# Column sums of two attention rows trade engines in a fused two-layer kernel

## The diff under test

GpSimd adds the columns of rows 0, 1, 3 and 4 instead of 0 to 3. VectorE adds those of row 2 instead of row 4, one addition in each of slots 20 to 24, between the weighted value and the expert scaling of the slot; before, it did its five additions in norm steps 0, 2 and 3. The waits of the row sums follow: the first now needs VectorE's row, and the fourth GpSimd's last row.

```diff
--- before.py
+++ after.py
@@ -50,7 +50,9 @@
 BY_POOL = list(range(1, OFFS, 2))
 BY_DVE = list(range(0, OFFS, 2))
 DVE_RING, POOL_RING = 4, 7
-POOL_ROWS = 4
+ROWS_POOL = [0, 1, 3, 4]
+ROW_DVE = 2
+POOL_ROWS = len(ROWS_POOL)
 DVE_ROWS = NB - POOL_ROWS
 
 BLK = 128
@@ -497,12 +499,13 @@
                     pl.tensor_tensor(rows(prod_p[:, n % POOL_RING, :]), rows(q[:]), head_shift(k_pad, SEQ[BY_POOL[n]]),
                                      ALU.mult).then_inc(S["prod_pool"], 1)
 
-            def column_sums(i, dy):
-
+            def column_sums(i, k):
+
+                dy = ROWS_POOL[k]
                 pl.wait_ge(S["ev_ready"], i * OFFS + NB * (dy + 1))
-                e, a, o = ev_row[dy], hs_a[:, dy % 2], hs[:, dy]
-                c = i * 5 * POOL_ROWS + 5 * dy
-                if dy >= 2:
+                e, a, o = ev_row[dy], hs_a[:, k % 2], hs[:, dy]
+                c = i * 5 * POOL_ROWS + 5 * k
+                if k >= 2:
                     pl.wait_ge(S["hsum_step"], c - 5)
                 pl.tensor_tensor(a[:, 0, :], e[:, 1, :], e[:, 2, :], ALU.add).then_inc(S["hsum_step"], 1)
                 pl.tensor_tensor(a[:, 1, :], e[:, 3, :], e[:, 4, :], ALU.add).then_inc(S["hsum_step"], 1)
@@ -523,8 +526,8 @@
                     pl.wait_ge(S["pre_bc"], m)
                     power("pre", rs0[:], var0[:], m)
                 if main:
-                    for dy in range(1, POOL_ROWS):
-                        column_sums(i, dy)
+                    for k in range(1, POOL_ROWS):
+                        column_sums(i, k)
                 if front:
                     if main:
                         pl.wait_ge(S["vsum_step"], 5 * i + 3)
@@ -1175,7 +1178,7 @@
 
             def dve_column_sums(i, n):
 
-                dy = NB - 1
+                dy = ROW_DVE
                 e, o, c = ev_row[dy], hs[:, dy], 5 * i
                 if n == 0:
                     ve.wait_ge(S["ev_ready"], i * OFFS + NB * (dy + 1))
@@ -1197,17 +1200,18 @@
 
                 c = 5 * i
                 if n == 0:
-                    ve.wait_ge(S["hsum_step"], i * 5 * POOL_ROWS + 5 * KW)
+                    ve.wait_ge(S["hsum_step"], i * 5 * POOL_ROWS + 10)
+                    ve.wait_ge(S["hsum_dve"], 5 * DVE_ROWS * (i + 1))
                     ve.tensor_tensor(vs[:, 0], hs[:, 1], hs[:, 2], ALU.add).then_inc(S["vsum_step"], 1)
                 if n == 1:
                     ve.wait_ge(S["vsum_step"], c + 1)
                     ve.tensor_tensor(win[:, 0], hs[:, 0], vs[:, 0], ALU.add).then_inc(S["vsum_step"], 1)
                 if n == 2:
-                    ve.wait_ge(S["hsum_step"], (i + 1) * 5 * POOL_ROWS)
+                    ve.wait_ge(S["hsum_step"], i * 5 * POOL_ROWS + 15)
                     ve.wait_ge(S["vsum_step"], c + 1)
                     ve.tensor_tensor(win[:, 1], hs[:, 3], vs[:, 0], ALU.add).then_inc(S["vsum_step"], 1)
                 if n == 3:
-                    ve.wait_ge(S["hsum_dve"], 5 * DVE_ROWS * (i + 1))
+                    ve.wait_ge(S["hsum_step"], (i + 1) * 5 * POOL_ROWS)
                     ve.tensor_tensor(vs[:, 1], hs[:, 3], hs[:, 4], ALU.add).then_inc(S["vsum_step"], 1)
                 if n == 4:
                     ve.wait_ge(S["vsum_step"], c + 4)
@@ -1321,6 +1325,8 @@
                             ve.wait_ge(S["hsum_step"], i * 5 * POOL_ROWS + 10)
                         ve.tensor_tensor(rows(ev_row[dy][:, o % NB, :]), rows(psE[:, o % 4, :]), head_shift(v_pad, o), ALU.mult)\
                             .then_inc(S["ev_ready"], 1)
+                        if s in XG and XG.index(s) in (1, 2, 3, 4, 5):
+                            dve_column_sums(i, XG.index(s) - 1)
                     if NORM <= s < NORM + WINS:
                         n = s - NORM
                         if main:
@@ -1333,14 +1339,6 @@
                             products(m, GROUPS[n])
                         if main and n in (0, 4, 5):
                             row_sums(i, (0, 4, 5).index(n) + 2)
-                        if main and n == 0:
-                            dve_column_sums(i, 0)
-                        if main and n == 2:
-                            dve_column_sums(i, 1)
-                            dve_column_sums(i, 2)
-                        if main and n == 3:
-                            dve_column_sums(i, 3)
-                            dve_column_sums(i, 4)
                         if main and n == 6:
                             vary_part(i, 0)
                         if main and n == 8:
```

## What the kernel has to compute

```python
# layer 0
patches = stack([x[:, :, i:i+Ho, j:j+Wo] for i in range(3) for j in range(3)])   # windows of 9 pixels
q, k, v = layernorm(patches) @ w_qkv.T
o = softmax(q k^T * hd**-0.5) v                     # per window and head
o = layernorm(o @ w_proj.T + b_proj)
x = x + overlap_add(o)                              # nine windows reach a pixel
t = t + sum_k top_p[k] * (layernorm(t) @ expert_w[top_i[k]] + expert_b)
# layer 1
x = x + conv_over_channels(layernorm(x)); t = t + recurrence(batchnorm(layernorm(t) @ W.T))
```

## The kernel as it stood

| | before |
|---|---|
| time, median of 3 (lowest to highest) | 8272.67 us (8271.38 to 8275.65) |
| profiled execution: time, span | 8269.63 us, 8267.9 us |
| PE busy | 7317.4 us, 89% |
| DVE busy | 4762.0 us, 58% |
| POOL busy | 3624.7 us, 44% |
| ACT busy | 2333.0 us, 28% |
| a round in the steady loop (first `ev` at 2017.09 us to the next at 2109.23 us) | 92.14 us |

### Profiler output for the unedited kernel

The page is one execution under the profiler, slowest core; times in us unless marked ns, Lnnn a source line. Parts: engine busy times, 40 slices in busy tenths (PEclk is TensorE's granted clock), DMA queues, the critical chain, the costliest instruction groups (busy, mean ns, idle before and its releaser), DMA issues.

```text
span 8267.9 us, 171358 instructions
## 1 busy us (share of the span) xinstructions
PE 7317.4 (89%) x61900; PEld 3632.4 (44%) x62605; DVE 4762.0 (58%) x8044; ACT 2333.0 (28%) x6594; POOL 3624.7 (44%) x2669
## 2 busy tenths in 40 slices
PE   6888888888888888888888888888889999999998
PEld 3444444444444444444444444444444444444444
DVE  5777777777777777777777877787600000000000
ACT  1222222222222222222222222222223333333333
POOL 4555655565656565656555655665400000000000
PEclk8999999999999999999999999999999999999999
DMA  0000000000000000000000000000000000000000
GB/s 14 12 12 17 12 12 12 17 12 12 12 17 12 12 12 16 13 12 12 16 13 12 12 16 13 12 12 16 9 23 23 23 23 23 23 23 23 23 23 18
DMA packets 149313, 128.85 MB, mean 16 GB/s; under 512 B 16024, under 2 KB 116512, under 8 KB 149280
## 3 DMA queue, kind: packets, MB, share of 16 engines
q1 hardware_dynamic: 149280, 128.43, 5.1%
HBM read 78.07 MB, written 50.33 MB: 16 GB/s over the span
## 4 chain that ended last, share of the span: by engine, by line
PE 39%; issue 33%; POOL 13%; DVE 10%; DMA 2%; ACT 2%; DVEq 0%; POOLq 0%; SPq 0%; ACTq 0%
POOL prod_p L497 10%; PE ps L552 7%; PE ps L766 5%; PE ps L717 4%; PE ps L835 3%; PE ps L803 2%; PE ps L639 2%; POOL rs L485 2%; DMA out<-hs 2%; PE ps L558 2%; DVE win L1204 1%; DVE win L1208 1%; POOL hs L364 1%; DVE win L1174 1%; PE ps L593 1%
## 5 line engine op out<-in xcount | busy, mean ns | idle before, releaser
L497 POOL TENSOR_TENSOR prod_p<-q,k_pad 128x512 f32<-128x512 f32 x768 | 1130.6, 1507 | 558.9 <-DVE win L1208 550.3
L336 PE MATMUL ps<-spread,ident_b 128*128 128x512 bf16 x3415 | 1329.2, 390 | 0.2 <-issue 0.2
L294 DVE TENSOR_SCALAR ps<-hs,tiny 128x256 f32<-128x256 f32 x128 | 94.0, 735 | 2117.0 <-ACT hs L348 2112.0
L328 PE MATMUL ps<-hs,v_rec 128*32 128x8 f32 x32768 | 1019.0, 187 | 213.4 <-ACT hs L348 208.3
L348 ACT ACTIVATE hs<-ps 128x8 f32<-128x8 f32 x4096 | 725.3, 177 | 1521.2 <-PE ps L328 1521.2
L328 PEld LDWEIGHTS ps<-hs,v_rec 128*32 128x32 f32 x32768 | 646.0, 108 | 1114.5 <-ACT hs L348 1114.1
L364 POOL TENSOR_TENSOR hs<-hs 128x256 f32<-128x256 f32 x128 | 109.4, 855 | 2136.5 <-ACT hs L348 2136.5
L485 POOL TENSOR_TENSOR rs<-var,minus_half 128x4 f32<-128x4 f32 (+1 forms) x256 | 373.2, 1458 | 1357.2 <-DVE var L1059 1319.2
L1322 DVE TENSOR_TENSOR ev<-ps,v_pad 128x512 f32<-128x512 f32 x1280 | 859.3, 685 | 147.8 <-PE ps L717 139.6
L717 PE MATMUL ps<-eT,spread 120*128 120x512 bf16 x2752 | 733.5, 380 | 129.8 <-DVE ev L1322 106.9
L538 POOL TENSOR_TENSOR rsy<-vary,minus_half 128x16 f32<-128x16 f32 (+1 forms) x192 | 433.3, 2268 | 557.3 <-DVE vary L1158 557.3
(11 more groups left out here) (217 smaller groups left out, 11568.6 us busy)
## 6 DMA issues: line engine op xcount, KB each, us to landing
xh<-x_halo SPq DMA_DIRECT2D x64, 384.0 KB, 3.3
xres<-x_halo SPq DMA_DIRECT2D x64, 256.0 KB, 3.4
xb_scratch<-xb SPq DMA_DIRECT2D x64, 256.0 KB, 3.6
wx_scratch<-wx SPq DMA_DIRECT2D x64, 256.0 KB, 2.0
hs<-wx_scratch SPq DMA_DIRECT2D x32, 512.0 KB, 3.9
hs<-xb_scratch SPq DMA_DIRECT2D x32, 512.0 KB, 4.2
out<-hs SPq DMA_DIRECT2D x32, 512.0 KB, 5.0
ok<-valid SPq DMA_DIRECT2D x64, 20.0 KB, 1.7
```

The costliest lines, as they stand in the source:

```text
L328: m = pe.matmul(psZ[32 * g:32 * g + 32, h, IMGS * j:IMGS * (j + 1)], v_rec[:, 32 * g:32 * g + 32], prev, start=False, stop=True, skip_grou ...
L336: pe.matmul(ps[:, 7, :], ident_b[:], spread[:, 0:4, :], start=True, stop=True, skip_group_check=True)
L497: pl.tensor_tensor(rows(prod_p[:, n % POOL_RING, :]), rows(q[:]), head_shift(k_pad, SEQ[BY_POOL[n]]), ALU.mult).then_inc(S["prod_pool"], 1)
```

## A guess before measuring

A chain changing engines, TensorE among the scalings and GpSimd in the norm stage, was taken to pace each round. Losses of 2.0 and 0.5 us less 1.3 and 1.0 net +0.2, +13 us over 64 rounds: 8288 us, range 8205 to 8365.

## On the chip

The kernel now needs 0.89% more time.

The kernel takes 8345.94 us after the change (8343.09 to 8349.40, four runs) against 8272.76 us before: 73 us more, a ratio of 1.0089 with a 95% interval of 1.0074 to 1.0104. The profiled execution took 8343.09 us, its span is 8341.4 us. The granted clock is the same in the two profiles, 0.981 and 0.979, and the recurrence behind the rounds takes as long as before (2264.4 and 2264.8 us from the last xb to the end).

What follows compares the result with a forecast made beforehand.

Steps and rivals of the forecast that it cites:

- Additions among the expert scalings: Expert slots: scaling, weighting and addition take about 1.9 us against TensorE's 1.43, three slots run over, 2.0 us lost.
- GpSimd's last row beside the row sums: Norm stage: GpSimd's fifth row waits for the last weighting, then disturbs the row sums behind it, 0.5 us more.
- Products: Norm stage on GpSimd: with five additions fewer beside them the twelve products approach 15.4 us, about 1.3 us given back.
- The power behind the products: Norm stage on GpSimd: the power falls from 2.53 us toward its undisturbed 1.01 us, some 1.0 us given back.
- a way to a faster kernel: Expert slots: GpSimd, waiting for rows, leaves additions at about 0.7 us; 1.3 lost, 2.2 back, 8215 us; faster 0.30.

## Review

### Why the prediction was right in direction and short in size

The change makes the kernel 73 us slower, 1.14 us for each of 64 rounds. The main cause is that five VectorE additions of 0.68 us were taken out of the norm stage, where they cost the chain 2.1 us in the median round, and put among the expert scalings, where they cost 2.0, and that the row which GpSimd took over in exchange ends so late that it costs another 1.1 us. Each of these was measured by leaving out one piece of work; xa and xb below are VectorE's sums behind the experts and behind the convolution, and counts of rounds are out of 58 steady ones read from the trace:

- **Additions among the expert scalings, forecast 2.0 us lost, measured 2.03.** The forecast reasoned that TensorE sets a pace of 1.43 us an expert there, that the idle time of VectorE (4.4 us a round) lies mostly in the first two slots, and that three slots would run over. Three slots did run over (the first two had 2.4 of the 4.4 us): with the additions left out the stretch from the first scaling to xa falls from 17.24 to 15.20 us and the kernel takes 8226 us instead of 8346. Half of it is the room that the additions take, half the wait for GpSimd: with GpSimd's row 3 left out all five additions take 0.68 us instead of up to 1.70, the stretch is 16.21 us and the time 8271 us.
- **GpSimd's last row beside the row sums, forecast 0.5 us, measured 1.09.** The mechanism was right and the size too small by half; this term is most of what the sum lacks. Row 4 can only start when the last weighted value is written, and it still runs when the second row sum starts. That row sum waits for GpSimd's last operation and takes 2.77 us instead of 1.75, on the chain between xa and the products. With row 4 left out it takes 1.75 us again and the kernel takes 8270 us. The delay of the weighted values by the additions is not the reason: with the additions left out the row sum still takes 2.84 us.
- **Products, forecast 1.3 us given back, measured 2.10.** The forecast put 12 x 1.28 = 15.4 us down as undisturbed and left about 1 us for two row sums. The undisturbed time was too high: in a round in which no product gave way they took 14.14 us. The disturbance was too low: where one row sum stopped one product (2.81 us instead of 1.27) they took 15.64. In the kernel before, leaving out the five additions alone brings them to the same 15.64 us and the time to 8155 us, 118 us or 1.8 us a round less.
- **The power behind the products, forecast 1.0 us given back, measured nothing.** This is the step whose reasoning failed. It was that with lighter traffic the power would run in its undisturbed 1.01 us. In 40 of 58 rounds it still takes 2.5 us, because the last row sum still runs beside it: both have moved by about the same. In the other 18 rounds the power does take 1.0 us, and those rounds are 0.3 to 0.4 us longer, because then the row sum comes later and the steps behind it with it. With GpSimd's row 3 left out the power took 1.0 us in every round, and the time from the first product to xb stayed at 22.17 us (22.16 in the median round after the change). The saving in the instruction is not a saving on the chain.

In sum the forecast had 2.0 + 0.5 - 1.3 - 1.0 = 0.2 us a round; measured were 2.03 + 1.09 - 2.10 - 0 = 1.0 us in the median round, and 1.2 us on the mean with the longer rounds, which the forecast did not have. Of the 0.8 us between the two sums, 0.6 are GpSimd's last row. That the two terms given back came to 2.1 us against 2.3 forecast is luck, as their errors, 0.8 too little and 1.0 too much, nearly cancel. The forecast also named a way to a faster kernel, a GpSimd that would leave the additions at 0.7 us while it waits for its rows. It came true for the last two additions (0.67 us each), not for the two before them (1.56 and 1.70 us), when GpSimd was adding row 3.

### What to carry to other kernels

Idle time of an engine that feeds a chain is worth only what lies in the slot where the new work is put: here 4.4 us of idle time could not take 3.4 us of additions, as two slots held 2.4 of it, the last two scalings, which got no addition, 1.5, and the slots between about 0.2 us each. The chain lost 1.0 us to that and another 1.0 to the waits for GpSimd. Before moving work of VectorE with both inputs in SBUF, look at what GpSimd does at the new place and in the time just behind it; an exchange of rows moves GpSimd's end too, and an operation that stands alone on the chain pays the whole wait. A shorter instruction is a gain only if the stretch of the chain around it becomes shorter too: the power went from 2.5 to 1.0 us in some rounds here, and the next sum on the chain (xb) came no earlier.

### What the runs showed that was not expected

The wait between the two engines does not always end with one instruction. In 3 of 57 rounds after the change the fourth row sum took 3.60, 4.75 and 4.80 us instead of about 2.2. In the last of them (VectorE, then GpSimd, timelines of the same stretch):

```profile
2094.06 4.80 DVE L1215 TENSOR_TENSOR vs<-hs 128x1536 f32<-128x1536 f32 x1
```

```profile
2083.06 14.14 POOL L499 TENSOR_TENSOR prod_p<-q,k_pad 128x512 f32<-128x512 f32 x12 [4.24 <-DVE win L1212]
2097.17 2.57 POOL L487 TENSOR_TENSOR rs<-var,minus_half 128x4 f32<-128x4 f32 x1
```

The row sum ends at 2098.86, 1.66 us behind the last of the products at 2097.20, so the products ran on without giving way once, at 14.14 / 12 = 1.18 us each. Two of them were issued after the row sum (at 2094.68 and 2095.92) and ended before it, and the power behind them waited for it instead (2.57 us). The round was 94.5 us long against 93.2. What decides who comes next between instructions that follow each other closely was not tried.
